# Graph attention on one core: the order of ScalarE's and VectorE's work inside a tile step

**Profiler page.** How to read it: one execution, slowest core, us unless ns; L and a number is a source line. 1 busy time by engine, 2 the same in 40 slices (tenths; PEclk the granted TensorE clock), 3 DMA queues, 4 the chain that set the end, 5 groups by cost and what they waited for, 6 DMA issues and landing times.

```text
span 751.8 us, 14742 instructions
## 1 busy us (share of the span) xinstructions
PE 732.3 (97%) x5281; PEld 633.5 (84%) x5281; DVE 665.1 (88%) x1480; ACT 385.8 (51%) x582; POOL 464.8 (62%) x780
## 2 busy tenths in 40 slices
PE   8899999999999999999999999999999999999994
PEld 7678888888888888888888888888888888888873
DVE  6989889999999888999999988999999988888875
ACT  4545545545545545545545545545545545545441
POOL 5866665665665665665665655665665665655676
PEclk9999999999999999999999999999999999999999
DMA  8986986579997688459999589547999745446664
GB/s 304 285 197 130 193 188 103 98 164 204 207 220 123 152 189 165 89 105 202 207 211 203 114 171 193 116 85 160 198 220 205 148 85 109 88 86 123 116 140 99
DMA packets 295304, 120.20 MB, mean 160 GB/s; under 512 B 269504, under 2 KB 286912, under 8 KB 295232
## 3 DMA queue, kind: packets, MB, share of 16 engines
q1 hardware_dynamic: 295008, 118.74, 75.7%
q0 software_dynamic: 224, 0.53, 0.2%
HBM read 43.52 MB, written 8.39 MB: 69 GB/s over the span
## 4 chain that ended last, share of the span: by engine, by line
PE 87%; DVE 6%; issue 3%; ACT 2%; POOL 1%; DMA 1%; SPq 0%; DVEq 0%; ACTq 0%
PE proj_ps L722 22%; PE ctx_ps L822 14%; PE ctx_ps L824 13%; PE ctx_ps L823 13%; PE scores_ps L801 7%; PE scores_ps L802 7%; PE scores_ps L804 7%; PE proj_ps L764 3%; DVE masked_scores L615 2%; ACT halves L507 1%; DMA nodes<-in_x 1%; DVE peaks L546 1%; DVE halves L672 0%; DVE xT_low L538 0%; DVE penalty L263 0%
## 5 line engine op out<-in xcount | busy, mean ns | idle before, releaser
L497 ACT ACTIVATE probs_ps<-masked_scores,neg_max 128x1024 f32<-128x1024 f32 x128 | 143.1, 1118 | 338.6 <-DVE neg_max L615 338.6
L822 PE MATMUL ctx_ps<-z,landing 128*128 128x256 f16 x1024 | 279.8, 273 | 3.1 <-DVE y L637 1.8
L824 PE MATMUL ctx_ps<-z,landing 128*128 128x256 f16 x1024 | 279.1, 273 | 0.0
L823 PE MATMUL ctx_ps<-z,landing 128*128 128x256 f16 x1024 | 279.1, 273 | 0.0
L672 DVE SCALAR_TENSOR_TENSOR halves<-probs_ps,halves 128x1024 f16<-128x1024 f32 x128 | 156.7, 1224 | 18.4 <-ACT halves L507 15.4
L615 DVE CUSTOM_DVE_ANT_0 masked_scores<-scores_ps,penalty 128x1024 f32<-128x1024 f32 x128 | 156.4, 1222 | 14.1 <-PE scores_ps L804 4.4
L431 POOL TENSOR_TENSOR var_eps<-moments,eps 128x1 f32<-128x1 f32 x126 | 23.9, 190 | 224.6 <-DVE moments L659 224.5
L507 ACT ACTIVATE halves<-probs_ps 128x1024 f16<-128x1024 f32 x128 | 130.1, 1016 | 0.2
L822 PEld LDWEIGHTS ctx_ps<-z,landing 128*128 128x128 f16 x1024 | 100.0, 98 | 28.0 <-issue 13.1
L801 PE MATMUL scores_ps<-k_high,q_high 128*128 128x512 f32 x256 | 112.0, 438 | 2.0 <-DVE neg_max L615 2.0
L824 PEld LDWEIGHTS ctx_ps<-z,landing 128*128 128x128 f16 x1024 | 100.2, 98 | 11.6
(11 more groups left out here) (106 smaller groups left out, 1214.8 us busy)
## 6 DMA issues: line engine op xcount, KB each, us to landing
adj_in<-in_adj SPq DMA_DIRECT2D x56, 512.0 KB, 4.5
nodes<-in_x SPq DMA_DIRECT2D x32, 256.0 KB, 3.6
out<-nodes SPq DMA_DIRECT2D x32, 256.0 KB, 4.6
nodes<-in_adj SPq DMA_DIRECT2D x8, 512.0 KB, 7.4
landing<-halves SPq DMA_TRANSPOSE x128, 4.5
landing<-in_L_gnn_Wc SPq DMA_DIRECT2D x2, 256.0 KB, 5.6
landing<-in_L_gnn_Wq SPq DMA_DIRECT2D x2, 128.0 KB, 5.0
landing<-in_L_gnn_Wk SPq DMA_DIRECT2D x2, 128.0 KB, 5.3
```

Source lines behind the costliest of these rows:

```text
L497: nc.scalar.activation(probs_ps[:, :], masked_scores[:, :], ACT.Exp, bias=neg_max[:, r:r + 1], scale=-1.0, accum_out=row_sum[:, r:r + 1]). ...
L822: nc.tensor.matmul(ps, high, zz[:, i, 0, :], start=i == 0, stop=False)
L823: nc.tensor.matmul(ps, high, zz[:, i, 1, :], start=False, stop=False)
L824: done = nc.tensor.matmul(ps, low, zz[:, i, 0, :], start=False, stop=i == TILES - 1)
```

**Starting point.**

- time, median of 3 runs: 753.72 us
- profiled execution, its own time: 753.62 us
- span of the profile: 751.8 us
- PE (TensorE matmul) busy: 732.3 us, 97%
- DVE (VectorE) busy: 665.1 us, 88%
- ACT (ScalarE) busy: 385.8 us, 51%
- POOL (GpSimd) busy: 464.8 us, 62%

**Computes.**

```python
# B=8 graphs, N=1024 nodes, E=256, FF=128, L=2 layers, all fp32
mask = rel_edges == 0
for k in range(L):
    q = jnp.einsum('bnd,fd->bnf', x, Wq[k]) + bq[k]
    kk = jnp.einsum('bnd,fd->bnf', x, Wk[k]) + bk[k]
    scores = jnp.einsum('bof,bif->boi', q, kk) / SCALE
    scores = jnp.where(mask, -10000000000.0, scores)
    attn = jax.nn.softmax(scores, axis=2)
    attn = jnp.where(mask, 0.0, attn)
    ctx = jnp.einsum('boi,bid->bod', attn, x)
    ctx = jnp.einsum('bnd,ed->bne', ctx, Wc[k])
    x = layer_norm(x + ctx, ln_g[k], ln_b[k])
```

**Modification.** ScalarE copies the projections of a step ahead of its exp (not in the very first step). VectorE makes the low halves of tile g-1 and then the low halves of the projections right behind the masked maximum of tile g; before, the low halves of tile g came at the end of step g, with the projections ahead of them. The small work of VectorE (reciprocal, y, statistics, penalty, peaks) thereby comes behind the projections. One wait is added on the first two transposes.

```diff
 # SyncE
             def transpose(p, v):
                 sp.wait_ge(lows16_made, p * STEPS + (v + 1))
+                if p == 0 and v < L:
+                    sp.wait_ge(proj_made, FIRST_GROUPS)
 # ScalarE
             def step(p, last, g):
+                if p > 0 or g > 0:
+                    projections(p, groups_of(last, g))
                 if exists(p, last, g):
...
                     nc.scalar.activation(probs_ps[:, :], masked_scores[:, :], ACT.Exp,
...
-                projections(p, groups_of(last, g))
+                if p == 0 and g == 0:
+                    projections(p, groups_of(last, g))
 # VectorE
                                                    accum_out=neg_max[:, r:r + 1]).then_inc(masked, 1)
+
+                if exists(p, last, g - 1):
+                    r = (g - 1) % 2
+                    dve.wait_ge(highs16_made, p * STEPS + g)
+                    nc.vector.scalar_tensor_tensor(out=halves16[r][:, 1, :], in0=probs_ps[:, :], scalar=UP,
+                                                   in1=halves16[r][:, 0, :],
+                                                   op0=ALU.mult, op1=ALU.subtract).then_inc(lows16_made, 1)
+                for laid in laid_in(p, last, g - 3):
+                    graph_scale(*laid)
+                projections(p, groups_of(last, g))
                 if exists(p, last, v):
...
                 if p == 0 and g == 2:
                     layer_scale()
-                for laid in laid_in(p, last, g - 3):
-                    graph_scale(*laid)
-                projections(p, groups_of(last, g))
-                if exists(p, last, g):
-                    dve.wait_ge(highs16_made, p * STEPS + (g + 1))
-                    nc.vector.scalar_tensor_tensor(out=halves16[g % 2][:, 1, :], in0=probs_ps[:, :], scalar=UP,
-                                                   in1=halves16[g % 2][:, 0, :],
-                                                   op0=ALU.mult, op1=ALU.subtract).then_inc(lows16_made, 1)
```

**Estimate beforehand.** TensorE was taken to set the time over most of the run. Nothing there, about 2.4 us less in the last stage and some 0.5 us more at the start summed to 2 us less: 751.8 us, range 750.4 to 753.5 us.

**After the run.** Change in run time: -0.43%.

The changed kernel takes 750.93 us (median of 14 runs) where the kernel before takes 754.16 us in the same comparison: ratio 0.9957, 95% interval [0.9946, 0.9967], some 3.2 us faster. The span of the profiled execution went from 751.8 to 748.5 us. The busy time of VectorE fell from 665.1 to 646.1 us with the same 1480 instructions, that of ScalarE rose from 385.8 to 411.4 us; TensorE stands at 98% of the span.

The account below looks back on a forecast made before the run.

Parts of the forecast that it names:

- nothing in the middle of the run: Most of the run: TensorE's matmuls run back to back, no instruction is added or removed, so nothing moves there.
- 2.4 us gained in the last stage: Last stage: five steps at 0.7 us make 3.5 us, against the residual 1.14 us later; net about 2.4 us less.
- 0.5 us lost at the start: First steps: peaks and penalty, now behind the projections, push the next maxima back; TensorE starts a later step some 0.5 us later.
- The way to slower that had been named: Steps with two projections and a penalty: VectorE waits for ScalarE's copies, 0.3 us in 16 stages, 4.8 us, 756.5 us; slower 0.08.
- 3.5 us from the maxima: Last stage: masked maxima every 4.72 us fall to TensorE's 4.02 us; five steps at 0.7 us make 3.5 us.
- 1.14 us because the residual y now follows the low halves: Last stage: the finished tile's residual comes 1.14 us later, and GpSimd's chain of normalisations to the end starts from it.
- TensorE's clock: Start: TensorE would start a later step some 0.5 us later, with its clock called uncertain; no size given for the clock.

**Why the prediction was right, and which of its terms were not.**

The forecast was 1.9 us less than the 753.72 us of before, from three terms: nothing in the middle of the run, 2.4 us gained in the last stage, 0.5 us lost at the start. Measured were 3.2 us less (ratio 0.9957 [0.9946, 0.9967]), so direction and range held, but as the sum of terms of other sizes: the loss at the start was a gain of 1.6 us, and the gain at the end was 0.4 to 0.6 us smaller than forecast. That the sum stayed within the range is partly luck.

**The main cause.** The change takes VectorE's low halves out from between a tile's exp and the next tile's masked maximum. It also takes the low halves of the projections out from behind VectorE's small work. That pays only where TensorE waits for VectorE, at the two ends of the run. In the last stage, which has no projections, the masked maxima came 4.72 us apart and now come 4.02 us apart, TensorE's own time for a step; from the 123rd of the 128 maxima to the end the profile went from 43.40 to 41.62 us. Between the first and the 15th maximum it went from 83.04 to 81.47 us. With the new order in the last stage alone the kernel was 2.2 us faster than before (ratio 0.9971 [0.9957, 0.9985]). The last stage has no projections, so the first of the two moves acts there alone; at the start both act, and no run separates them.

**Nothing in the middle: right.** TensorE is busy without a gap there, and the 108 steps between the 15th and the 123rd maximum took 607.98 us before and after. With the old order put back in the first eight steps alone, 2.1 us were gained, no more than by the last stage (2.2 us). The way to slower that had been named, VectorE falling behind in steps with two projections and a penalty, did not come about: in 140 us of the middle VectorE waited 7.4 us for ScalarE's copies of the projections and 1.8 us for its high halves before, and for neither after; it waits 17.0 us for TensorE's scores instead.

**The last stage: right, a little too large.** 2.4 us was forecast (3.5 us from the maxima, less 1.14 us because the residual y now follows the low halves); 1.8 us and in a second profile of the changed kernel 2.0 us were measured. The last maximum came 3.3 us earlier against the middle of the run (727.23 us instead of 732.05 us, less the 1.52 us gained ahead), near the forecast 3.5 us, but the stretch behind it grew from 19.75 to 21.27 us, by 1.5 us and not by 1.14 us (in the second profile to 21.00 us). y of that tile now stands behind the low halves, GpSimd's chain of norms starts from its statistics, and in the first profile these also took 0.33 us longer behind y (1.30 instead of 0.97 us). Where one norm was moved from GpSimd to VectorE as well, the last stage fell to 40.13 us in one profile and was 43.03 us in another, in which the last transposing DMA took 1.23 us longer and TensorE's last context 1.68 us longer, at a slow clock: behind GpSimd's chain these two are next. The same slow last context hid the gain in the profile with the new order in the last stage alone (43.04 us).

**The start: the step that failed.** The prediction counted what VectorE gets in front of its next maxima, penalty and peaks pushed behind projections for which it must wait, and made 0.5 us of loss from it. That loss exists and is larger: VectorE waits 1.79 us in the first step, and with penalty and peaks put back into that wait the kernel was 5.7 us and, on another chip, 5.1 us faster than before (the changed kernel beside it 3.0 us), with 79.62 and 79.81 us between the first and the 15th maximum. What was left out is what leaves the path: one low-halves operation, 1.14 us of VectorE's time, no longer stands in front of each next maximum, and the low halves of the projections no longer stand behind the small work (in the seventh step the low half of xT was done 4.46 us after the masked maximum began, now 3.59 us). So TensorE's wait for the low half of xT fell from 2.29 to 0.73 us in the third step, and a second one in the seventh, 1.09 us, went away. It came back, with the whole gain of the start lost, when the steps five to eight alone had the old order (83.66 us between the first and the 15th maximum); with the old order in the first four alone the gain stayed (80.98 us). Both figures hold a seam of up to 1.14 us, one step with two low-halves operations in the former and one with none in the latter, so they do not size it. TensorE's idle time at full clock does: from 24 to 44 us, about the first four steps, it is 4.2 us with the old order and with the new, from 44 to 64 us 1.45 us with the old and none with the new.

**The clock: no term.** The prediction left TensorE's clock open. Before, the granted clock fell to 0.57 in 32 to 36 us after TensorE had been idle for 2.29 us. Two other profiles with the old order in the start kept 1.00 there, one of them after the same wait (2.30 us), and took as long to the 15th maximum (83.17 and 83.08 us for 83.04 us). With the old order in the first four steps alone the clock fell to 0.79 in 32 to 40 us, and yet the gain was there (80.98 us). The Trainium skill, "TensorE: Matmul & The Clock Gate", Part 1, says that the clock has a full and a half level and that activity decides between them; the trace agrees with the two levels (0.21 and 0.11 us a matmul in one last context). By that rule the shorter waits might have gained by keeping the full clock; the runs show no such gain at the start, where TensorE waits for VectorE either way. At the very end it is otherwise: in the kernel with one norm moved to VectorE a slow clock in the last context made the end 1.68 us later.

**Both parts are needed.** VectorE's new order alone took 906.62 us (ratio 1.198): its projections wait for copies that ScalarE makes behind exp, which VectorE itself has just released, up to 1.94 us at a time and 232.5 us in all. The Trainium skill, "TensorE: Matmul & The Clock Gate", "Architectural detail", calls ScalarE and VectorE strict first-in, first-out; the trace agrees, since VectorE's small work, ready long before, stood behind that wait. ScalarE's new order alone changed nothing (ratio 1.0011 [0.9996, 1.0027]).

**What to carry to other kernels.**

Cut the trace at one instruction that recurs in every step, and compare the distances before and after: it shows at once in which steps a reordering acts, and here the answer was the first eight and the last six of 128. When the order of an in-order engine is turned, price both sides: what newly stands in front of the operation that others wait for, and what no longer does. Turn it on two engines together if they hand work to each other, and look at the first and last steps by themselves, where the new order may open a wait that other work can fill.

**What the runs showed of the hardware that was not expected.**

The last transposing DMA of a run (128x2048 fp16) is not steady: its piece in the chain of waits was 4.28 us in one execution and 5.51 us in another of the same kernel (the one with the layer norm of the third tile from the end moved to VectorE). TensorE waited 0.86 us for it in the first and 2.09 us in the second, and only in the second its last context slowed to 0.21 us a matmul. In other kernels with the new order in the last stage waits of 2.08 and 2.02 us were followed by the same slow context, and one of 2.04 us was not. What makes the DMA take longer, and what decides on the clock behind it, stayed open.

The time to the first masked maximum varies by some 4 us from one execution to another, more than the whole change is worth, and it goes with TensorE's granted clock in the first 17 us, here in the profile of before, in the second of the changed kernel and in the second with the norm moved:

```profile
0.00:17.00 17.00, 13.77 (x72) 11.72 (x73) 10.65 (x21) 7.61 (x12) 7.83 (x14) 1.00 0.87 295
...
0.00:17.00 17.00, 13.62 (x61) 11.58 (x62) 8.62 (x14) 6.67 (x11) 6.91 (x13) 0.90 0.83 278
...
0.00:17.00 17.00, 12.85 (x50) 10.70 (x51) 7.63 (x12) 5.71 (x9) 6.39 (x12) 0.80 0.84 283
```

In the five profiles with 1.00 the first masked maximum begins at 17.4 to 17.9 us, in the six with 0.90 at 19.5 to 20.7 us, in the three with 0.80 at 21.5 to 21.6 us. Why the clock differs from one execution to another stayed open. A single profile's span says little about a change of this size; the distance between two of its steps does, with an eye on the clock at both ends.
